# A decoder layer on eight cores: one explicit list of steps in place of the order formulas

**Profiler page.** One profiled execution on the slowest core, in us unless ns is written; L12 is line 12 of the kernel. 1 busy time (PEld: TensorE's weight loads), 2 busy tenths in 40 slices (PEclk: granted clock), 3 DMA queues, 4 the chain that ended last, 5 costly groups with the idle time before them and its releaser, 6 DMA issues.

```text
span 250.8 us, 4134 instructions; the slowest of 8 cores (246.5 to 250.8 us)
## 1 busy us (share of the span) xinstructions
PE 197.6 (79%) x1608; PEld 153.7 (61%) x1608; DVE 152.3 (61%) x311; ACT 110.9 (44%) x225; POOL 87.8 (35%) x98
## 2 busy tenths in 40 slices
PE   0779958899979989998514744167699899999994
PEld 0667748676646755765313612156699789998982
DVE  2725797975795273351748989688424276667223
ACT  2336985363353056467464414532110736664110
POOL 3760008962171020101159670729200434454000
PEclk9999995999995799999955695556799999999998
DMA  6995320001980000000999100000400006200002
GB/s 158 263 327 174 65 44 3 3 3 22 272 298 15 0 5 0 3 3 4 303 312 303 32 0 0 0 0 3 173 3 0 0 3 223 124 3 0 0 3 84
DMA packets 6503, 20.24 MB, mean 81 GB/s; under 512 B 1388, under 2 KB 2476, under 8 KB 4852
## 3 DMA queue, kind: packets, MB, share of 16 engines
q1 hardware_dynamic: 6340, 19.92, 25.5%
q10 hardware_dynamic: 144, 0.07, 0.1%
HBM read 18.05 MB, written 0.52 MB: 74 GB/s over the span
## 4 chain that ended last, share of the span: by engine, by line
PE 42%; DVE 32%; ACT 14%; issue 5%; DMA 4%; POOL 2%; SPq 1%; DVEq 0%; POOLq 0%; ACTq 0%
PE banks L865 7%; PE banks L778 6%; PE banks L779 5%; PE banks L780 5%; DMA wqkv_raw<-wqkv 4%; ACT high L717 3%; PE banks L830 3%; PE banks L850 3%; DVE negm L1121 3%; DVE stack L458 3%; ACT qst L635 3%; PE banks L827 2%; DVE xn L1083 2%; DVE hd L1343 2%; PE banks L848 2%
## 5 line engine op out<-in xcount | busy, mean ns | idle before, releaser
L596 POOL TENSOR_TENSOR low<-raw,high 128x512 fp32r<-128x512 f32 x22 | 30.0, 1385 | 62.9 <-ACT high L717 62.8
L651 ACT ACTIVATE probs<-banks 128x512 f32<-128x512 f32 x40 | 23.7, 598 | 32.8 <-PE banks L850 32.6
L1121 DVE TENSOR_REDUCE negm<-banks 128x1 f32<-128x384 f32 (+3 forms) x44 | 26.2, 637 | 14.3 <-PE banks L830 14.0
L778 PE MATMUL banks<-xT_h,high 128*128 128x256 f32 x88 | 25.1, 285 | 1.6 <-DVE hd L1343 1.6
L779 PE MATMUL banks<-xT_l,high 128*128 128x256 f32 x88 | 24.8, 282 | 0.0
L780 PE MATMUL banks<-xT_h,low 128*128 128x256 f32 x88 | 24.7, 281 | 0.0
L830 PE MATMUL banks<-kst,qst 97*128 97x128 f32 (+3 forms) x64 | 20.6, 394 | 0.0
L717 ACT ACTIVATE high<-raw 128x512 fp32r<-128x512 f32 (+1 forms) x33 | 19.0, 640 | 0.1
L583 POOL TENSOR_TENSOR hT_l<-cx,hT_h 128x256 fp32r<-128x256 f32 x8 | 5.8, 729 | 37.4 <-ACT hT_h L657 37.4
L865 PE MATMUL banks<-probs,v 128*32 128x128 f32 x320 | 17.5, 291 | 0.7 <-ACT probs L651 0.7
L850 PE MATMUL banks<-qst,kst 99*128 99x512 f32 x40 | 17.9, 448 | 0.0
(11 more groups left out here) (211 smaller groups left out, 498.2 us busy)
## 6 DMA issues: line engine op xcount, KB each, us to landing
raw<-ffn SPq DMA_DIRECT2D x11, 1060.0 KB, 10.5
wqkv_raw<-wqkv SPq DMA_DIRECT2D x4, 288.0 KB, 8.4
x<-x SPq DMA_DIRECT2D x4, 256.0 KB, 4.7
wo_raw<-wo SPq DMA_DIRECT2D x1, 1024.0 KB, 7.1
w_raw<-w SPq DMA_DIRECT2D x1, 1024.0 KB, 8.2
qst<-qst SPq DMA_DIRECT2D x3, 256.0 KB, 2.9
ga_raw<-ga SPq DMA_DIRECT2D x1, 512.0 KB
d_raw<-d SPq DMA_DIRECT2D x1, 512.0 KB, 9.9
```

Source lines behind the costliest of these rows:

```text
L596: pool.tensor_tensor(low[i][:, a:b], raw[i][:, a:b], high[i][:, a:b].bitcast(F32), ALU.subtract).then_inc(lo_ready, 1)
L651: act.activation(probs[:, (n - 1) % PROBS, :, :], bank("scores", qt, u).rearrange("p (h q) -> p h q", q=P), ACT.Exp, scale=SCALE).then_inc ...
L778: pe.matmul(to, w_hi, m_hi, start=start, stop=False, skip_group_check=True)
L1121: dve.tensor_reduce(negm[:, qt, h0:h0 + heads], bank("max", qt, u)[:, 0:heads * n].rearrange("p (h n) -> p h n", n=n), AX.X, ALU.max, nega ...
```

**Starting point.**

| what | value |
|---|---|
| time, median of 3 runs | 252.48 us (251.74 to 252.73) |
| the profiled execution | 252.62 us, span 250.8 us on the slowest core (246.5 to 250.8) |
| TensorE matmul busy | 197.6 us, 79% |
| VectorE busy | 152.3 us, 61% |
| ScalarE busy | 110.9 us, 44% |
| GpSimd busy | 87.8 us, 35% |
| the chain that ended last | PE 42%, DVE 32%, ACT 14%, issue 5%, DMA 4% |
| granted TensorE clock, mean of the profiled core | 0.873 |

**Computes.**

```python
x = x + attention(layernorm(x), Wqkv_w, Wqkv_b, out_w, out_b)
    # 16 heads of 32, ONE key head and ONE value head for all of them, causal softmax, out projection
x = x + smooth_quant_mlp(layernorm(x), w, d)
    # per-column factors sqrt(amax_x / amax_w), int8 rounding by rows, x_q @ w_q.T, scales undone;
    # a = silu(gate) * up; the same again with d
x = x + ffn(layernorm(x))
    # gate and up: x @ W + shared low rank + 8 experts of low rank weighted by a top-2 router;
    # hidden = silu(gate) * up; down: the same three parts again. DFF = 1376
```

**Modification.** The five generators are gone and `ORDER` is one written list, in another order. The same steps are in it, apart from the `fill` steps, whose number and places differ (the digit is the count). `max` units of a tile now come in any order, so `max_` waits for the query rows of a group at the first step that uses the group.

```diff
@@ -65,148 +65,39 @@
-def first_steps():
...
-def attention_steps():
...
-def quantised_steps(n, *splits):
...
-def mlp_steps():
...
-def feed_forward_steps():
...
-ORDER = [*first_steps(), *attention_steps(), *mlp_steps(), *feed_forward_steps()]
+ORDER = [tuple(int(part) if part.isdigit() else part for part in step.split(".")) for step in """
+ln1_stats.0 ln1_stats.1 ln1_norm.0 ln1_stats.2 ln1_stats.3 fill.10 ln1_norm.1 split_wqkv.0 ln1_norm.2 turn1.0
+fill.12 turn1.1 split_wqkv.1 fill.13 split_wqkv.2 ln1_norm.3 split_wqkv.3 fill.1 turn1.2 fill.3 turn1.3
+fill.26 q.0 q.1 kv q.2 v q.3 max.0.2 max.0.0 split.0 max.0.1 fill.3 max.0.3 max.1.5 max.1.0 rows.0 max.1.4
+max.1.6 max.1.7 max.1.2 max.1.3 max.1.1 max.2.5 scores.0.0 max.2.1 scores.0.1 max.2.3 rows.1 values.0.0
+max.2.4 max.2.8 split_wo.0 max.2.2 max.2.0 split_wo.1 max.2.7 split_wo.2 sums.0.0 scores.0.2 max.2.6
+values.0.1 scores.0.3 max.2.10 max.2.9 max.2.11 values.0.2 values.0.3 bias scores.1.0 max.2.12 max.2.14
+scores.1.1 context.0.0 max.2.13 max.2.15 scores.1.2 sums.0.1 context.0.1 split_context.0.0 scores.1.3 max.3.1
+sums.1.0 values.1.0 values.1.1 rows.2 scores.1.4 values.1.2 values.1.3 max.3.2 split_wo.3 max.3.4 context.1.0
+mlp_load values.1.4 split_context.0.1 max.3.3 max.3.6 out.0 split_context.1.0 scores.1.5 ln2_stats.0 max.3.5
+max.3.0 scores.1.6 scores.1.7 values.1.5 scores.2.0 max.3.7 values.1.6 ln2_norm.0 values.1.7 sums.1.1 max.3.8
+max.3.10 scores.2.1 max.3.9 turn2.0 context.1.1 values.2.0 scores.2.2 xmax.0 max.3.12 scores.2.3 turned2.0
+values.2.1 split_context.1.1 max.3.11 max.3.13 scores.2.4 values.2.2 max.3.15 split_small max.3.14 scores.2.5
+scores.2.6 scores.2.7 out.1 values.2.3 values.2.4 values.2.5 ln2_stats.1 rows.3 ln2_norm.1 values.2.6
+scores.2.8 scores.2.9 sums.2.0 context.2.0 scores.2.10 xmax.1 split_context.2.0 values.2.7 values.2.8 sums.2.1
+scores.2.11 values.2.9 scores.3.0 scores.3.1 turn_w.0 context.2.1 turn2.1 scores.3.2 scores.3.3 values.2.10
+wmax_of.0 turned2.1 values.2.11 values.3.0 split_context.2.1 values.3.1 values.3.2 scores.3.4 scores.3.5 out.2
+turned_w.0 turned_w.1 scores.3.6 turn_w.1 values.3.3 values.3.4 wmax_of.1 ln2_stats.2 scores.3.7 turn_w.2
+values.3.5 turned_w.2 turn_w.3 scores.3.8 wmax_of.2 values.3.6 ln2_norm.2 values.3.7 scores.3.9 wmax_of.3
+scores.3.10 values.3.8 sums.3.0 values.3.9 turn2.2 turned_w.3 scores.3.11 context.3.0 xmax.2 scores.3.12
+values.3.10 scores.3.13 values.3.11 scores.3.14 values.3.12 scores.3.15 load.1 values.3.13 values.3.14
+values.3.15 turned2.2 turn_d.0 split_context.3.0 sums.3.1 turn_d.2 context.3.1 out.3 dmax_of.0
+split_context.3.1 turned_d.0 dmax_of.2 wmax ln2_stats.3 ln2_norm.3 load.2 fill.16 fill.9 turned_d.2 load.3
+xmax.3 turn2.3 xp amax.0 load.4 load.5 s_cols.0 s_rows.0 q_rows.0 turned2.3 rowmax.0 split.1 fill.5 fill.6
+split.2 fill.15 fill.8 w_rows.0 split.3 product quantise.0 undo.0 turn_a.0 load.6 undo.1 undo.2 undo.3
+gated_a.0 turn_a.2 gated_a.2 s_rows.1 q_rows.1 turned_a.0 turned_a.2 amax.1 s_cols.1 rowmax.1 fill.4 w_rows.1
+quantise.1 product2 undo2 ln3_stats.0 fill.6 fill.38 ln3_stats.1 ln3_norm.0 ln3_norm.1 turn3.0 turn3.1 split.4
+fill.2 fill.6 low_in router main.0 logits split.5 route main.1 main.2 split.6 w_turn y main.3 low.0 hidden.0
+low.1 low.2 hidden.1 hidden.2 low.3 load.9 split.7 main.4 hidden.3 down.0 main.5 low.4 hidden.4 load.10 down.1
+split.8 down.2 low.5 hidden.5 down.3 main.6 low.6 hidden.6 down.4 split.9 main.7 down.5 low.7 down.6 hidden.7
+main.8 low.8 split.10 down.7 main.9 low.9 hidden.8 hidden.9 down.8 main.10 low.10 hidden.10 yd store.0 down.9
+down.10 store.1 rank.0 rank.1
+""".split()]
@@ -808,15 +699,18 @@
                     mm = pe.transpose(ps[:, kt * HD:(kt + 1) * HD], vT[HD:2 * HD, kt * P:(kt + 1) * P], cst[HD:2 * HD, HD:2 * HD])
                 mm.then_inc(v_ps, 1)
+            arrived = set()
+
             def max_(qt, u):
                 g, h0 = MAX_UNITS[qt][u]
                 heads, n = HEADS_AT_ONCE[qt], (qt + 1) * P
-                if qt == 0 and u == 0:
+                if not arrived:
                     pe.wait_ge(k_lo, 1)
                     pe.wait_ge(consts_ready, 6)
                     pe.wait_ge(zero_row, 16)
                     pe.wait_ge(masks_ready, 3)
-                if qt == 0:
+                if g not in arrived:
+                    arrived.add(g)
                     if g < KT - 1:
                         pe.wait_ge(q_moved[g], 16)
                     else:
```

**Forecast.** The prediction let time move only where TensorE waited or ran at a low clock. Gains of 3, 1, 1 and 1.5 us sum to 6.5 us: 252.5 - 6.5 = 246.0 us, range 241.5 to 251.0 us.

**Outcome.** The kernel now needs 7.9% less time.

The changed kernel takes 232.67 us (median of 4 runs, 231.68 to 233.75); the kernel before, beside it on the same chip, 252.47 us (251.74 to 252.73). The ratio is 0.9214, with a 95% interval of 0.9162 to 0.9265: 19.8 us less. That lies outside the predicted range of 241.5 to 251.0 us.

A forecast was written before the change was run, and what follows sets the result against it.

The forecast's parts named there:

- The work is the same, so the time moves only where TensorE waited or ran at a low clock: Whole kernel: the prediction's starting step, which limits gains to TensorE's waits and low clock, seen in four places, 6.5 us together.
- The first term: Attention, 64 to 89 us: work between `ln2_norm.0` and `turn2.0` keeps TensorE busy, so the clock falls less; 3 of 5 us.
- The second term: Attention, 38 to 48 us: `scores.0.0` begins after one maximum of the third tile, not five; 1 us gained.
- The third term: Between the two `turn3`, both needed by `low_in`: ten fills that stood for 1.07 us are gone; 1 us gained.
- The fourth term: Feed-forward: `split.6` on ScalarE moves ahead of `y`, no longer delaying `hidden.0`, whose bank `main.4` needs; 1.5 us gained.
- The quantised layer between is bound by VectorE in an unchanged order: Quantised layer between attention and feed-forward: VectorE sets its time and keeps its order; no gain counted.
- The way to a slower time that I had named: VectorE meets `sums` and `ln2_stats` too early, maxima come late, TensorE stalls on banks, the clock falls; near 256 us.

**Why the prediction missed: two mechanisms left out, and the largest term less than half its size.**

The order was right in sign and far off in size: 246.0 us predicted, 232.67 measured, 6.5 us of gain against 19.8. The main cause of the gain is attention: with the new order of the attention steps alone the kernel took 240.5 us instead of 251.9, and TensorE went from the first to the last values in 58.14 us instead of 68.43, busy all the time at full clock. The other large part is that GpSimd's splitting of two feed-forward tiles no longer runs beside VectorE's short operations in the quantised layer: with those two put back alone the changed kernel took 239.7 us and not 232.7.

**"The work is the same, so the time moves only where TensorE waited or ran at a low clock": this step failed.** The values products use 32 columns of the array (128*32 in the rows), those around them 128. Each change back and forth costs TensorE time that counts as busy: by the starts about 0.1 us ahead of the values and 0.2 us behind them, and there the weights of the next product load only with it and not a product earlier. The new list has 24 runs of values, the old one 38. Pulling them apart in the changed kernel, to 36 runs, with TensorE never idle and the clock at 1.00, cost 4.0 us in the stretch and 4.1 us in all; putting them in pairs in the kernel before, 19 runs, took 5.0 us out of TensorE's own issue time. With 0.26 to 0.34 us a run the 14 runs are worth 3.7 to 4.8 us, and the two traces show 4.2. By the Trainium skill's page "TensorEngine Tiling (Array Packing)", section "Key Properties", "Changing tiling mode (not just tile) drains the TensorE". The traces agree with that rule, without showing that it is the cause: the cost of a run was measured by the order alone, and the values differ from their neighbours also in taking two matmul rows a product. The prediction gave the runs no term.

**The first term, a stand before the second layer norm's transposes of tile 0 and the low clock behind it, was right in place, less than half in size, and wrong in its reason.** 3 us were counted; that stand of 1.6 us and 5.1 us lost to the clock went, and 1.5 us of other stands besides. The gain had been put on more work between the normalisation and `turn2.0`: two values, three maxima and one scores unit. The new list has one values, not two, and the old one had one values, two maxima and one scores unit there, so one maximum more is all that was added. The normalisation itself took 2.50 us because GpSimd was splitting the small weights, and 0.54 us where it was not. With that splitting moved alone, and nothing put in between, the stand and the whole fall of the clock were gone: the stretch lost 5.9 us and the kernel 4.0.

**The second term, an earlier start of the scores, was right.** 1 us was counted. The first values come 3.8 us earlier on the median core (45.9 us against 49.7), and 2.2 us of that is work moved behind them, which leaves 1.6. Between the first maximum and the first values TensorE had stood for 4.0 to 4.5 us in three waits; now it stands for 2.7 to 2.8 us on seven cores, all at the first maximum, and for 3.6 on one. With the attention order alone, and the fills of the kernel before, the first values come at 46.0 us: the order does it.

**The third term, ten fills between the two `turn3`, came out in number, but holds only at the low clock.** 1 us was counted for taking them away, and the stretch from `turn3.0` to `low_in` lost 1.06. Two things changed there, the fills and the clock. The kernel before, slowest core:

```profile
176.85 1.09 PE L980 MATMUL banks<-cst,xn 128*128 128x128 f32 x4 [2.66 <-DVE xn L1083]
177.73 1.27 PE L959 MATMUL banks<-ident_bf 128*128 128x128 bf16 x10
178.79 1.06 PE L980 MATMUL banks<-cst,xn 128*128 128x128 f32 x4
```

Where both `turn3` ran at a clock of 0.50, the second started 1.95 us behind the first with the ten fills (176.85 to 178.79 us) and 1.00 us behind without them, in the changed kernel with `split.4` and `split.5` put back; `low_in` followed at 4.47 and 3.54 us. So there they cost 0.9 us. At full clock they cost nothing: 3.09 us with all fills as before in the changed kernel, and 3.09 us also on the two cores of the kernel before whose clock was 1.00 there. The changed kernel has full clock there on all eight cores, so the clock alone would have given what it gained. What brought the clock back is not shown: TensorE stood for 0.3 to 1.2 us ahead of `turn3` and not for 2.4 to 3.5, but the two cores at full clock before had stood for 3.3 and 3.5.

**The fourth term, `split.6` out of the way of `hidden.0`, was about right.** 1.5 us were counted. TensorE's wait of 1.56 us ahead of `main.4` is gone, with one of 0.50 us later on; a wait of 0.90 us ahead of `w_turn` is new; and from `main.0` to the last matmul the kernel takes 61.19 us instead of 62.47. No run isolates this one.

**"The quantised layer between is bound by VectorE in an unchanged order", which put it at nothing: this step failed.** VectorE's order is indeed the same, but its durations are not. `split.4` and `split.5` moved behind `turn3`, and operations of 1.23, 0.76 and 2.74 us became 0.17, 0.16 and 1.28 us; the stretches from `turn2.3` to `low_in` lost 5.2 us together, the third term's 1.06 among them. Putting the two back cost 7.0 us, of which 2.5 are a half-rate `low_in` that the kernel before did not have. The fills, on the other hand, 78 more of them, were worth only 1.0 us by the ratios to 1.6 by the times.

On the median core the last matmul ends 20.0 us earlier. The parts are 8.3 us from stands and clock in attention, 4.2 from the runs of values, 1.6 from the earlier start, 5.2 in the quantised layer and 1.3 in the feed-forward: 20.6 us, as medians of stretches do not add exactly. The way to a slower time that I had named, VectorE held up by `sums` and `ln2_stats` and TensorE standing on banks, did not happen: from the first values to the last there is no stand on any core.

**What to carry to other kernels.**

Before an order is called neutral on the engine that bounds it, look at what stands side by side on it: products of another kind between full ones (32 columns wide in this kernel) cost about 0.3 us a run, so put them in runs. Read the durations of one operation against each other within a trace: a VectorE operation that took 2.50 us in one place and 0.55 in another had a GpSimd operation beside it here, and moving that off is worth the wait, the waits behind it, and the clock.

When TensorE stands ahead of a dense stretch, price the clock too: 1.63 us of standing went with 5.1 us lost behind it. And take fills for what they are: 78 of them gained 1.0 to 1.6 us, and ten between two steps cost nothing at full clock and 0.9 us at half.

**What the runs showed of the hardware.**

The price of a stand in clock is not fixed. In the kernel before all eight cores stood for 3.17 us in attention; three of them lost 3.4 us to the clock there and five 5.1 us. With values in pairs in the kernel before, the stand ahead of `turn2.0` was 2.24 us on core 1 and on core 7; the clock from 76 to 82 us was 0.66 on the one and 1.00 on the other. A stand of 1.33 us with `split_small` moved left the clock at 1.00.

A stream of matmuls that never idles can still lose a third of a microsecond at each run of other products: between the changed kernel and the same with values apart, TensorE's busy time and its granted clock in attention read the same, 100% and 1.00, and 4.0 us lie between them. Neither the busy share nor the clock shows such a loss; only the distance from start to start does.
